# First attention: inverse denominators spread as two fp16 parts, and the gate's weight pieces loaded behind a step's operands

## What was changed

Instead of one fp32 block of inverses, VectorE now makes two fp16 parts in one 128x128 block. It rounds the inverse to fp16 (`den_hi`, slot 12), and then subtracts this value only in the rows that the mask selects (`den_parts`, slot 13): a row with mask 0 keeps the inverse, written as fp16, and a row with mask -1 holds what the rounding left. The selecting matrix puts each denominator into eight rows, as before, of which the spreading matrix used one; now the mask holds -1 in the second of the eight, and the spreading matrix adds the first two. The spreading matrix is made by GpSimd in fp32, as a sum of two columns of the identity, and written once as fp16 by ScalarE between steps 0 and 1. The selecting and the spreading matrix are both scaled by 1/512, which cancels. The four products of a step are fp16 x fp16. The buffers of the parts are `hi_st` and `lo_st`, which are free in this stage.

On SyncE's queue the four pieces of the gate's weights are issued in steps 4, 7, 10 and 13 behind the operands, instead of at the end of steps 3, 6, 9 and 12 in front of the operands of the step after.

```diff
--- before.py
+++ after.py
@@ -45,6 +45,7 @@
 OP_TILE = 6
 LEAD = 10
 OPS = 6
+DEN_GAIN = 1.0 / S
 ONES = float(np.full(2, 1, np.float16).view(np.float32)[0])
 V_GAIN = 4.0
 
@@ -214,12 +215,14 @@
         ynT = sb("ynT", [P, 6, P])
 
 
-        den_inv, den_sel, spread = ynT[:, 0, :], ynT[:, 1, :].rearrange("p (k e) -> p k e", k=QT), ynT[:, 2:, :]
+        den_inv, den_sel, spread_32 = ynT[:, 0, :], ynT[:, 1, :].rearrange("p (k e) -> p k e", k=QT), ynT[:, 2:, :]
+        den_hi, den_parts, spread = hi_st[:, 0:P], hi_st[:, P:2 * P], lo_st[:].rearrange("p (k n) -> p k n", k=QT)
         x_mask = v_g[:].rearrange("p b t e -> p (b t e)")[:, 0:S // 2].bitcast(BF16)
         x_masked = [c_o[:, 0:S], c_o[:, S:2 * S], region_w[:, NQ * 2 * P:3 * S]]
         rot = region_w[:, 0:2 * H]
         rope_a = region_w[:, 2 * H:3 * H]
         mvs = sb("mvs", [P, 2 * NT])
+        den_mask = mvs[:, 0:1]
         ves = sb("ves", [P, 1])
         rstds = sb("rstds", [P, NT])
         st3 = sb("st3", [P, 3, 2, 6])
@@ -334,7 +337,7 @@
         mT_done, m_hi_ready, m_lo_ready = sem("mT_done"), sem("m_hi_ready"), sem("m_lo_ready")
         st_mm, p_ready, pv_done = sem("st_mm"), sem("p_ready"), sem("pv_done")
         vg_ready = sem("vg_ready")
-        pair_ready, den_done, den_spread = sem("pair_ready"), sem("den_done"), sem("den_spread")
+        pair_ready, den_done, den_spread, spread_ready = sem("pair_ready"), sem("den_done"), sem("den_spread"), sem("spread_ready")
         o_copied, den_rec, att_ready, att_hi_ready, att_lo_ready = sem("o_copied"), sem("den_rec"), sem("att_ready"), sem("att_hi_ready"), sem("att_lo_ready")
 
         lora_loaded, lora_mm, lora_ready, lora_stored = sem("lora_loaded"), sem("lora_mm"), sem("lora_ready"), sem("lora_stored")
@@ -507,11 +510,11 @@
             load_kern(2)
             for k in range(2, NI - 2):
                 load_qk(k + 2)
+                if k >= 4 and k % 3 == 1:
+                    sp.dma_start(ctx_parts[:, k // 3 - 1, :], d["ctx"].rearrange("p w k n -> p (w k) n")[:, k // 3 - 1, :]).then_inc(xw_loaded, 16)
                 load_max(k + 1)
                 store_kern(k)
                 load_kern(k + 1)
-                if k % 3 == 0:
-                    sp.dma_start(ctx_parts[:, k // 3 - 1, :], d["ctx"].rearrange("p w k n -> p (w k) n")[:, k // 3 - 1, :]).then_inc(xw_loaded, 16)
             sp.dma_start(wqkv, d["wqkv"].rearrange("p o k n -> p (o k) n")).then_inc(xw_loaded, 16)
             load_max(NI - 1)
             store_kern(NI - 2)
@@ -696,9 +699,10 @@
             pool.memset(den_sel, 0.0).then_inc(made, 1)
             pool.wait_ge(made, 6)
             for n in range(QT):
-                pool.memset(den_sel[:, n, n * A_HD // QT:(n + 1) * A_HD // QT], 1.0).then_inc(made, 1)
-                pool.tensor_copy(spread[:, n, :].rearrange("p (j e) -> p j e", j=A_REP),
-                                 ident[:, n * A_HD // QT:P:A_HD].unsqueeze(2).broadcast_to([P, A_REP, A_HD])).then_inc(made, 1)
+                pool.memset(den_sel[:, n, n * A_HD // QT:(n + 1) * A_HD // QT], DEN_GAIN).then_inc(made, 1)
+                pool.tensor_tensor(spread_32[:, n, :].rearrange("p (j e) -> p j e", j=A_REP),
+                                   *(ident[:, n * A_HD // QT + m:P:A_HD].unsqueeze(2).broadcast_to([P, A_REP, A_HD]) for m in range(2)),
+                                   ALU.add).then_inc(made, 1)
             pool.sem_inc(att_lo_ready, 1)
             pool.sem_inc(att_ready, 1)
             pool.sem_inc(den_done, 2)
@@ -936,6 +940,9 @@
                         max_hi(k + 1)
 
             step(0, done=0)
+            act.wait_ge(made, 14)
+            act.wait_ge(staged_out[0], K_STORED + 64)
+            act.activation(lo_st[:], spread_32.rearrange("p k n -> p (k n)"), ACT.Copy, scale=DEN_GAIN).then_inc(spread_ready, 1)
             step(1, done=1)
             for k in range(2, NI - 2):
                 step(k)
@@ -1274,6 +1281,8 @@
                 dve.wait_ge(m_hi_ready, i + 1)
                 dve.tensor_tensor(m_lo[:], psum[0:16, 6, 0:P], m_hi[:], ALU.subtract).then_inc(m_lo_ready, 1)
 
+            dve.tensor_reduce(den_mask, ident[:, 1:P:A_HD // QT], AX_X, ALU.add, negate=True)
+
             for i in range(Q_EARLY, NI):
                 for n in early_scores(i, 0):
                     maximum(n // 16, n % 16)
@@ -1288,6 +1297,14 @@
             def invert(i):
                 dve.wait_ge(den_done, 2 * i + 4)
                 dve.reciprocal(den_inv, psum[:, 7, 0:P]).then_inc(den_rec, 1)
+
+            def round_inverse(i):
+                dve.wait_ge(den_rec, 3 * i + 1)
+                dve.tensor_copy(den_hi, den_inv).then_inc(den_rec, 1)
+
+            def inverse_parts(i):
+                dve.wait_ge(den_rec, 3 * i + 2)
+                dve.scalar_tensor_tensor(den_parts, den_hi, den_mask, den_inv, ALU.mult, ALU.add).then_inc(den_rec, 1)
 
             def normalise(i):
                 dve.wait_ge(o_copied, i + 2)
@@ -1311,6 +1328,10 @@
                         normalise(k - 2)
                     if n == 11 and done > 0:
                         invert(k - 1)
+                    if n == 12 and done > 0:
+                        round_inverse(k - 1)
+                    if n == 13 and done > 0:
+                        inverse_parts(k - 1)
                     if n == 5:
                         kern_lo(k)
 
@@ -1327,6 +1348,8 @@
             normalise(NI - 2)
             split_lo(NI - 2)
             invert(NI - 1)
+            round_inverse(NI - 1)
+            inverse_parts(NI - 1)
             normalise(NI - 1)
             split_lo(NI - 1)
 
@@ -1771,9 +1794,9 @@
 
             def spread_inverse(i):
 
-                pe.wait_ge(den_rec, i + 1)
+                pe.wait_ge(den_rec, 3 * i + 3)
                 for q in range(QT):
-                    mm = pe.matmul(psum[:, 7, q * P:(q + 1) * P], spread[:, q, :], den_inv, start=True, stop=True)
+                    mm = pe.matmul(psum[:, 7, q * P:(q + 1) * P], spread[:, q, :], den_parts, start=True, stop=True)
                 mm.then_inc(den_spread, 1)
 
 
@@ -1799,7 +1822,7 @@
             pe.wait_ge(qk_lo, NI + 4)
             pe.wait_ge(made, 14)
             step(1, done=1)
-            pe.wait_ge(made, 14)
+            pe.wait_ge(spread_ready, 1)
             for k in range(2, NI - 2):
                 step(k)
             for i in (NI - 2, NI - 1):
```

## The program it belongs to

```python
q = bitnet_linear(hidden_states, q_weight, q_scale)
k = bitnet_linear(hidden_states, k_weight, k_scale)
v = bitnet_linear(hidden_states, v_weight, v_scale)
q = q.reshape(b, s, N_HEADS, HEAD_DIM).transpose(0, 2, 1, 3)
k = k.reshape(b, s, N_KV_HEADS, HEAD_DIM).transpose(0, 2, 1, 3)
v = v.reshape(b, s, N_KV_HEADS, HEAD_DIM).transpose(0, 2, 1, 3)
k = jnp.repeat(k, N_REP, axis=1)
v = jnp.repeat(v, N_REP, axis=1)
scores = jnp.einsum('bhqd,bhkd->bhqk', q, k) / np.sqrt(HEAD_DIM)
attn = jax.nn.softmax(scores, axis=-1)
out = jnp.einsum('bhqk,bhkd->bqhd', attn, v)
out = out.transpose(0, 2, 1, 3).reshape(b, s, HIDDEN)
return bitnet_linear(out, o_weight, o_scale)
...
gate = jnp.einsum('bli,oi->blo', g_in, mlp_in_w[0])
up = jnp.einsum('bli,oi->blo', u_in, mlp_in_w[1])
mlp_out = jax.nn.silu(gate) * up
```

## Baseline

| | before |
|---|---|
| median of 3 runs | 949.19 us (945.77 to 951.01) |
| the profiled execution's own time | 947.53 us |
| its span | 945.8 us |
| mean granted clock of TensorE, as a share of full speed | 0.934 |

### Its profile

One profiled execution on the slowest core, in us unless ns is written; L12 is line 12 of the kernel. 1 busy time (PEld: TensorE's weight loads), 2 busy tenths in 40 slices (PEclk: granted clock), 3 DMA queues, 4 the chain that ended last, 5 costly groups with the idle time before them and its releaser, 6 DMA issues.

```text
span 945.8 us, 15035 instructions
## 1 busy us (share of the span) xinstructions
PE 834.6 (88%) x5594; PEld 450.7 (48%) x5594; DVE 648.4 (69%) x1348; ACT 418.0 (44%) x819; POOL 305.9 (32%) x297
## 2 busy tenths in 40 slices
PE   4899689999999999899996778877799999999977
PEld 2675233333343333356664323236556656656633
DVE  7865367787887874467786667435678778679661
ACT  4466415676676767223343356533232332332310
POOL 2000004676676767310100135342232232232210
PEclk9899799999999999999997578768799999999997
DMA  8664522141322222111225431110001001001011
GB/s 329 235 231 137 167 73 90 60 111 47 108 79 77 88 67 96 57 45 42 79 68 167 182 97 59 47 43 17 1 1 47 16 30 45 10 35 34 7 38 45
DMA packets 75625, 75.78 MB, mean 80 GB/s; under 512 B 37493, under 2 KB 63877, under 8 KB 74918
## 3 DMA queue, kind: packets, MB, share of 16 engines
q1 hardware_dynamic: 74998, 68.77, 23.8%
q10 hardware_dynamic: 560, 6.12, 1.7%
HBM read 53.56 MB, written 21.04 MB: 79 GB/s over the span
## 4 chain that ended last, share of the span: by engine, by line
PE 67%; DVE 11%; ACT 7%; DMA 5%; SPq 4%; issue 4%; POOL 2%; POOLq 0%; DVEq 0%; ACTq 0%; PEldq 0%
PE psum L1625 6%; PE psum L1707 6%; PE psum L2013 6%; PE psum L1988 5%; PE psum L1758 5%; PE psum L1747 5%; PE psum L1949 4%; PE psum L1815 4%; PE psum L1822 3%; PE psum L1768 3%; PE psum L1915 3%; DMA ops<-q_scr 2%; SPq L536 2%; PE psum L1893 2%; PE psum L2001 2%
## 5 line engine op out<-in xcount | busy, mean ns | idle before, releaser
L1271 DVE TENSOR_REDUCE m_neg<-psum 128x1 f32<-128x512 f32 x256 | 164.5, 682 | 43.6 <-PE psum L1707 41.6
L911 ACT ACTIVATE region_x<-psum 128x512 f32<-128x512 f32 x256 | 140.8, 596 | 64.0 <-PE psum L1747 63.8
L679 POOL TENSOR_TENSOR region_p<-region_x 128x2048 f32<-128x2048 f32 x32 | 145.3, 4539 | 42.0 <-ACT region_x L911 25.7
L1707 PE MATMUL psum<-ops 96*128 96x512 f16 x256 | 97.0, 387 | 13.1 <-DMA ops<-q_scr 11.8
L1747 PE MATMUL psum<-ops 98*128 98x512 f16 x256 | 95.7, 381 | 1.7 <-ACT region_x L911 1.5
L1625 PE MATMUL psum<-region_x,region_w 128*128 128x512 f16 x320 | 77.0, 398 | 3.0 <-ACT region_w L849 3.0
L1707 PEld LDWEIGHTS psum<-ops 96*128 96x128 f16 x256 | 24.8, 97 | 93.5 <-DVE m_neg L1271 64.0
L2013 PE MATMUL psum<-ynT,region_w 128*128 128x128 f32 x512 | 63.5, 288 | 6.3 <-ACT ynT L1055 6.3
L1758 PE MATMUL psum<-region_x,v_g 128*32 128x512 f32 x512 | 67.8, 604 | 0.0
L2013 PEld LDWEIGHTS psum<-ynT,region_w 128*128 128x128 f32 x512 | 61.9, 203 | 10.0 <-ACT ynT L1055 10.0
L1815 PE MATMUL psum<-sign_o_all,region_a 128*128 128x512 f16 x256 | 60.2, 387 | 4.3 <-DVE region_p L1338 2.8
(11 more groups left out here) (236 smaller groups left out, 1485.4 us busy)
## 6 DMA issues: line engine op xcount, KB each, us to landing
ops<-q_scr SPq DMA_DIRECT2D x48, 128.0 KB, 2.6
region_a<-in_x SPq DMA_DIRECT2D x8, 512.0 KB, 8.5
region_a<-in_w_q SPq DMA_DIRECT2D x8, 512.0 KB, 7.1
region_w<-in_w_o SPq DMA_DIRECT2D x8, 512.0 KB, 4.0
region_w<-in_kern SPq DMA_DIRECT2D x16, 256.0 KB, 2.9
kern_scr<-region_w SPq DMA_DIRECT2D x32, 128.0 KB, 1.9
region_p<-in_x SPq DMA_DIRECT2D x8, 512.0 KB, 3.6
region_a<-kern_scr ACTq DMA_DIRECT2D x1, 4096.0 KB
```

The lines of the kernel that those rows point to most:

```text
L679: pool.tensor_tensor(pair_sum[:, n], prob_a[:, 2 * n], prob_a[:, 2 * n + 1], ALU.add).then_inc(pair_ready, 1)
L911: act.activation(prob_a[:, kt, j, :], psum[:, (0, 4, 5)[(16 * i + n) % 3], :], ACT.Exp, scale=A_SCALE).then_inc(p_ready, 1)
L1271: dve.tensor_reduce(m_neg[:, i % 3, n:n + 1], psum[:, 1 + (16 * i + n) % 3, :], AX_X, ALU.max, negate=True).then_inc(s_max, 1)
L1707: pe.matmul(psum[:, 1 + (16 * i + n) % 3, :], qa_op[u][0:A_MAX, j, qt * P:(qt + 1) * P], k_op[u][0:A_MAX, :], start=True, stop=True).then_ ...
```

## Measured

New time over old: 0.9927, so faster.

| | before | changed |
|---|---|---|
| median of 12 runs | 947.83 us (941.1 to 954.26) | 940.61 us (937.09 to 947.99) |
| ratio of the times | | 0.9927, 95% interval 0.9903 to 0.9951 |
| the profiled execution's own time | 947.53 us | 940.52 us |
| its span | 945.8 us | 938.8 us |
| granted clock of TensorE | 0.934 | 0.93 |

By the ratio the change makes the kernel 6.9 us faster (0.73% of 947.83), 4.6 to 9.2 us by the interval. Each ratio in this text compares the single runs, slow ones left out, and not the medians, so that what it gives in microseconds can differ from the difference of the medians (here 7.2 us).

What follows compares the result with a forecast made beforehand. TensorE was taken to set the pace in the first attention, 14.67 us a step. 2 + 0.6 - 0.5 + 3.1, about 5 us, put at 6 off 949.2 us, gave 943 us, range 937 to 949 us.

Steps and rivals of the forecast that it cites:

- The waits for operands: First attention: weight pieces ahead of a step's operands cost 0.77 us each, 3.1 us for four; nearly all should go.
- Cheaper products: Spreading the inverse denominators: four fp16 products replacing eight fp32 records give TensorE 0.5 to 0.6 us a step.
- VectorE's queue: Ahead of the maximum that a score's load awaits, rounding and mask product take 0.4 us a step.
- The net: First attention's steps: 0.15 us gained a step after VectorE's cost, 2 us over 14 steps.
- The tail: End of the first attention: 0.6 us gained, as the last spreading isn't behind VectorE.
- The ScalarE copy: After step 0 of the first attention: one copy takes at most 0.6 us back.
- the sum of about 5 us: Whole kernel: 2 + 0.6 - 0.5 + 3.1; put at 6 us, as the VectorE operations may be shorter than priced.
- Adding the parts up: Whole change: the spreading's 2 and 0.6 us, less 0.5 for the copy, plus 3.1 for the loads, simply summed.
- The way to slower: First attention: two SBUF-only VectorE operations meet GpSimd's sum every step, 3 us each, about 985 us; slower had chance 0.07.

## Afterwards

### Why the prediction was right, and which of its steps were off

The forecast was 943 us, 937 to 949 us, faster with a chance of 0.58. The kernel took 940.61 us against 947.83 us: 0.9927 times as long (0.9903 to 0.9951), by the ratio 6.9 us less, where 6 were forecast. The main cause: four pieces of the next layer's weights, 512 KB each, no longer stand on SyncE's queue in front of a step's operands. Their move alone makes the kernel 5.4 us faster by the ratio (0.9943, 0.9915 to 0.9971; medians 942.15 against 947.05 us), while with the fp16 spreading of the inverses alone no gain is seen (947.44 us, ratio 0.9994, 0.9958 to 1.003). With the pieces out of the way the spreading counts as well: by the traces of one execution each, the first attention is 3.8 us shorter with both than with the move alone (210.79 against 214.56 us from the first reciprocal to the last; 217.88 us before). The times of the runs, whose intervals overlap, neither show nor exclude these 3.8 us.

A step is measured here from the start of one reciprocal to the next; an undisturbed one has no wait for operands.

- **The waits for operands, priced at 3.1 us by the length of the steps: right.** Twelve steps took 179.48 us, 3.44 us over twelve undisturbed ones of 14.67 us. With the pieces moved and nothing else, they took 176.04 us, 12 x 14.67, with no remainder. The list of TensorE's waits put only 3.0 us down to these loads over the whole stage, one wait at its start among them; the period of the steps was the fuller measure. The forecast that nearly all of it goes by moving the pieces held in that kernel. In the changed kernel 1.17 us came back, in one step, in which a DMA issue ahead of the operands lasted 1.44 us.
- **Cheaper products, 0.5 to 0.6 us of TensorE a step: a little low.** With the products in fp16 and no further VectorE work (the second fp16 part of the inverse left out), an undisturbed step took 14.00 us instead of 14.67: 0.67 us.
- **VectorE's queue takes 0.4 us of it back: right, in size and in place.** With the rounding and the product with the mask taken out, a step went from 14.40 to 14.00 us; with the two added to the kernel before, from 14.67 to 15.07 us. Both ways the score's weight load just ahead of the spreading shows it, waiting 0.69 us for a maximum with them and 0.38 us without. The net is 0.27 us a step where 0.15 was forecast, and all of that miss lies in the products.
- **The tail, 0.6 us, because the last spreading isn't behind VectorE: too small, and for another reason.** There the spreading does wait for VectorE, once 0.83 us. The tail gave 1.58 us (38.40 to 36.82 us from the thirteenth reciprocal to the last), and the same 36.82 us stood in the kernel with the fp16 spreading alone. Of that, 1.3 us lie in one step (the one before the last reciprocal but one, 12.36 to 11.05 us). There ScalarE had sat idle for 1.81 us, waiting for a slice of the dense kernel, and now did for 0.51 us:

```profile
373.51 0.63 ACT L924 ACTIVATE region_w<-region_w 128x512 f16<-128x512 f32 x1 [1.81 <-DMA region_w<-in_kern]
```

```profile
366.06 0.63 ACT L928 ACTIVATE region_w<-region_w 128x512 f16<-128x512 f32 x1 [0.51 <-DMA region_w<-in_kern]
```

The three traces with fp32 spreading have 1.56 to 1.94 us there, the three with fp16 spreading 0.39 to 0.59 us. Why this load lands sooner after its issue with them is open; no run isolates it.
- **The ScalarE copy, up to 0.6 us against the gain: not seen.** It lasts 0.62 us, but the first reciprocal starts at 174.34 us, against 174.62 us before.
- **From the sum of about 5 us to 6 us off: right by luck.** The reason given was that the two VectorE operations may be shorter than priced. They take 0.55 us together (0.21 and 0.34), where two of 0.27 us were counted, and cost the 0.40 us of the sum. What made up for it were the products and the tail.
- **Adding the parts up: the step that failed.** The sum took the spreading and the loads as independent. In the traces they are not. A shorter step asks for its operands sooner, while the queue that brings them starts from the maxima of the step before and takes as long as ever. Of the landing of the last operand behind a piece, a step of 15.07 us hides 3.6 to 3.7 us, one of 14.67 us hides 3.3 us, and one of 14.40 us hides 3.0 to 3.1 us. So with the pieces still in front, the shorter step alone adds some 0.27 us of wait to each of the four steps, 1.1 us in all. The trace of that kernel has more: the time beyond undisturbed steps rose from 3.45 to 7.35 us, more than the 3.24 us that twelve shorter steps save. Of the rise 3.07 us fall in one step, where an issue of 1.60 us met a piece, TensorE's products stood still for 1.97 us, and the granted clock then fell to 0.50 (1.2 GHz), which took 1.50 us of the 3.07. This is one execution; that others of this kernel have such a step is not shown. By the ratios, 0.6 us for the spreading alone and 5.4 us for the move alone against 6.9 us for both, the intervals are too wide to tell how the parts act on each other. The forecast for the whole came out because both parts were changed together.
- **The way to slower, VectorE held up by GpSimd for 3 us in every step: real, but only in the tail.** In the changed kernel:

```profile
358.94 4.54 POOL L682 TENSOR_TENSOR region_p<-region_x 128x2048 f32<-128x2048 f32 x1 [0.33 <-PE psum L1791]
...
361.80 1.77 DVE L1303 CAST hi_st<-ynT 128x128 f16<-128x128 f32 x1
...
363.60 0.35 DVE L1307 SCALAR_TENSOR_TENSOR hi_st<-hi_st,mvs,ynT 128x128 f16<-128x128 f16 x1
```

The rounding starts while GpSimd's sum runs and ends 0.1 us after it (363.57 against 363.48), 1.77 us long instead of 0.21; in the step after it lasts 2.04 us, and TensorE's spreading waits 0.83 us for what follows it. The price stayed small: without the two operations the tail took 36.43 us instead of 36.82. In the steps ahead of the tail the two operations fall into the gap between two sums, and the rounding keeps its 0.21 us. The Trainium skill, page "SBUF — State Buffer", section "Who interferes with whom", says that casts can enter a mode that uses the port pair shared with GpSimd, and that whichever comes second is blocked for the other's whole instruction. The end of the rounding right behind the end of the sum agrees.

### What to carry to other kernels

Where a queue brings a step's operands at a fixed delay after something in the step before, a saving in the step goes first into waiting for them where they already come late (here 0.27 us saved, 0.27 us more waited in each step with a piece in front); look at the period of the steps that carry an extra transfer against one that carries none, and move that transfer behind the operands before shortening the step. When work moves from the engine that sets the pace to one with idle time, look at the place in its queue where it lands: here 0.55 us of new VectorE instructions cost 0.40 us a step on an engine that is busy 70% of the span, because they came ahead of a maximum that a score waited for. And don't add the parts of a change that share a wait.

### What the runs showed of the hardware

- Issuing a transfer on SyncE's queue lasts 0.4 to 0.5 us for most of the loads here, but in every trace a few in the first attention last 1.0 to 1.9 us, most of them in its first half. Most cost TensorE nothing: with the move of the pieces alone, issues of 1.33, 1.23 and 1.43 us stood among the operands, and no step was longer. In the changed kernel one of 1.44 us ahead of the operands came with a wait of 1.17 us. What makes them long wasn't isolated.
- A 512 KB piece in front of the operands delays their last part twice: by its own issue, 0.45 us, and by a landing of 3.9 to 5.1 us, against a median of 2.6 to 2.7 us. Behind them it still stands next to them: in the step with the issue of 1.44 us the last operand, issued just before the piece, took 3.74 us to land. With issues of normal length there is room for this: the steps with the third and the fourth piece had no wait.
- After a standstill of 1.97 us of TensorE's products the granted clock was 0.50 (1.2 GHz) from 258.2 to 260.2 us, and the step lost 1.50 us by it, on top of the wait. So this load, 2.15 us late, cost 3.65 us.
- Four fp16 products of 128 columns with their weight loads hold TensorE for 0.39 us, about 0.10 us each, which is the length of one 128x128 fp16 weight load. The eight fp32 records for the same product held it for 1.00 us.
- The same reciprocal of 128 columns from PSUM took 0.95 us whether it wrote fp32 or fp16.
- From the last reciprocal to the end, the six traces take 551.0 to 555.3 us though this part is the same program, so a difference of 2 us in one execution's span says nothing of the change; the periods of undisturbed steps within one trace repeat to 0.01 us.
